# The last two clips multiplied by all experts in place, and the slot stretch interleaved with the two draining turns

**Profiler page.** The page is one execution under the profiler, slowest core; times in us unless marked ns, Lnnn a source line. Parts: engine busy times, 40 slices in busy tenths (PEclk is TensorE's granted clock), DMA queues, the critical chain, the costliest instruction groups (busy, mean ns, idle before and its releaser), DMA issues. The chain is left out here.

```text
span 2738.8 us, 46536 instructions
## 1 busy us (share of the span) xinstructions
PE 2321.3 (85%) x16776; PEld 1321.6 (48%) x16776; DVE 1682.3 (61%) x3372; ACT 1250.3 (46%) x1848; POOL 1551.3 (57%) x1842
## 2 busy tenths in 40 slices
PE   9668999898999999999999899889998898886452
PEld 5334544554455555555555545544554555543341
DVE  2674766666676666666666666666666666664110
ACT  6323545455544454554455454555444545553110
POOL 2343656666666665665665666666666665300477
PEclk9868999999999999999999999999999999997655
DMA  9124401111111111111111111111111111100640
GB/s 219 42 82 128 122 25 32 37 40 40 40 40 40 40 40 39 39 39 39 38 38 33 26 28 27 37 36 36 36 36 36 36 36 36 31 5 4 168 110 12
DMA packets 139922, 134.90 MB, mean 49 GB/s; under 512 B 17489, under 2 KB 134661, under 8 KB 137958
## 3 DMA queue, kind: packets, MB, share of 16 engines
q1 hardware_dynamic: 123494, 123.43, 17.7%
q0 software_dynamic: 16384, 10.90, 1.7%
HBM read 100.91 MB, written 42.85 MB: 52 GB/s over the span
## 5 line engine op out<-in xcount | busy, mean ns | idle before, releaser
L713 POOL TENSOR_SCALAR pick<-kept_iota,place 125x150 f32<-125x150 f32 x1488 | 1243.3, 854 | 80.2 <-PE ps L815 53.0
L743 POOL DMA_INDIRECT slots<-rows,slot x96 | 116.9, 1218 | 872.3 <-DVE slot L1687 777.1
L1410 DVE TENSOR_REDUCE nmax<-ps 100x4 f32<-100x1500 f32 x192 | 329.5, 1716 | 92.8 <-PE ps L830 89.2
L1137 ACT ACTIVATE probt<-ps 125x1200 f32<-125x1200 f32 x192 | 224.7, 1170 | 93.9 <-PE ps L853 89.8
L925 PE MATMUL ps<-cen,f1w 128*128 128x375 f32 x512 | 211.1, 538 | 41.5 <-ACT ff L1177 30.0
L850 PE MATMUL ps<-bq,kt 32*125 32x300 f32 x1536 | 167.3, 508 | 42.1 <-ACT probt L1137 24.5
L1177 ACT ACTIVATE ff<-ps,vec 128x750 f32<-128x750 f32 x128 | 113.4, 886 | 180.2 <-PE ps L925 176.6
L830 PE MATMUL ps<-kt,bq 32*100 32x375 f32 x1536 | 176.4, 529 | 15.9 <-DVE nmax L1410 12.1
L934 PE MATMUL ps<-ff,f2c 128*128 128x375 f32 x512 | 171.7, 477 | 0.0
L925 PEld LDWEIGHTS ps<-cen,f1w 128*128 128x128 f32 x512 | 97.1, 205 | 149.6 <-ACT ff L1177 70.2
L1852 POOL DMA_INDIRECT out<-done,ids x128 | 127.6, 997 | 58.4 <-issue 36.2
(11 more groups left out here) (303 smaller groups left out, 4562.0 us busy)
## 6 DMA issues: line engine op xcount, KB each, us to landing
spread<-place_scratch SPq DMA_DIRECT2D x64, 585.9 KB
spread<-place_scratch SPq DMA_DIRECT2D x64, 293.0 KB
slots<-empty SPq DMA_DIRECT2D x8, 1950.0 KB, 21.0
held<-slots SPq DMA_DIRECT2D x16, 975.0 KB
p_xin<-in_x SPq DMA_DIRECT2D x32, 336.0 KB
xin<-in_x SPq DMA_DIRECT2D x32, 336.0 KB
out<-rows SPq DMA_DIRECT2D x32, 187.5 KB
out<-done,ids POOLq DMA_INDIRECT x128, 2.2
```

Of the source, the lines that this page charges most:

```text
L713: last = pool.tensor_scalar(pick[:, c, KTOP * h:KTOP * h + KTOP], kept_iota[0:LC, :], place[:, c, h:h + 1], None, ALU.is_equal)
L743: pool.indirect_dma_start(out=slots_d[:, :], out_offset=bass.IndirectOffsetOnAxis(ap=slot[:, k:k + 1], axis=0), in_=rows[:, k, :], in_offs ...
L1137: act.activation(probt[:, c, :, :], ps[0:LC, 0:NP, 0:PQ], ACT.Exp).then_inc(sA["prob_ready"], 1)
L1410: dve.tensor_reduce(nmax[:, n, m, :], ps[0:QC, 0:NP, 0:LH], AX.X, ALU.max, negate=True)\
```

**Starting point.**

| | kernel before |
|---|---|
| time, median of 3 runs | 2738.34 us |
| time of the profiled execution | 2740.78 us |
| span of the profiled execution | 2738.8 us |
| mean granted TensorE clock | 0.912 |
| busy: TensorE matmul | 2321.3 us (85%) |
| busy: VectorE | 1682.3 us (61%) |
| busy: GpSimd | 1551.3 us (57%) |
| busy: ScalarE | 1250.3 us (46%) |

**Task.**

```
logits = xf @ switch_w.T + switch_b                  # xf: all 32 x 375 tokens, normalised
probs = softmax(logits); route_probs = max(probs); routes = argmax(probs)
oh = one_hot(routes, 16)
pos = cumsum(oh, axis=0)[own expert] - 1             # place in the queue of the expert, over all clips
keep = pos < capacity                                # capacity = int(1.2 * 12000 / 16) = 900
y = einsum('ecd,efd->ecf', buf, expert_w) + expert_b # buf: the kept tokens by expert and place
out = h + where(keep, y[routes, pos], xf) * route_probs
```

**Modification.** Clips 30 and 31 are no longer scattered into the slots. Their tokens are multiplied on the spot by all 16 experts: three tiles of 125 tokens, four products of 512 columns each, and for each of 16 experts one multiply-add on VectorE that adds the product scaled by the token's one-hot entry to its row. A clip's output is stored once that is done; clip 30's part is written into the turn of clip 31, clip 31's comes after it. The stretch over the slots starts once clip 29 is scattered, and is cut into steps (one group per step) that stand between the pieces of the two draining turns in the programs of TensorE, ScalarE and VectorE: twelve steps in each turn, six more beside the products of clip 31, the rest behind them. Three experts' slots are held at a time in place of twelve, the buffers of sums go from four to eight and the turned tiles from three to two, all of them in tiles of the attention that are free by then. GpSimd's indirect writes, 128 as before, follow clip 29's scatter in its program. Turns before the draining ones are as they were.

```diff
+ND = B - 2
...
-        with ExitStack() as part:
-            finish(nc, part, ps, ident, ew_t, slots_d, out, sem, s_in)
...
+    NR, NY, NE = 2, 8, 3
+    held = probt[0:SP_].rearrange("p c j q -> p (c j q)")[:, 0:NE * ST * ROW].rearrange("p (e t w) -> p e t w", e=NE, t=ST)
+    ids = xc[0:SP_].rearrange("p n l -> p (n l)").bitcast(U32)[:, 0:E * ST].rearrange("p (e t) -> p e t", e=E)
+    turned = [one[:, :, :].rearrange("p n l -> p (n l)")[:, 0:4 * SP_] for one in (kt, heads)]
+    done = pick[0:SP_].rearrange("p c q -> p (c q)")[:, 0:NY * 512].rearrange("p (y t d) -> p y t d", y=NY, t=4)
+    own_t = xt[:, 0, :]
+    groups = [(e, 4 * h) for e in range(E) for h in range(ST // 4)]
+    NG = len(groups)
+    loaded, ew_t = v["s_in"][0:NE], v["ew_t"]
...
+    reused = dict(f_turned=(v["s_xt"], B), f_copied=(v["s_xc"], B), f_y_done=(v["s_q"], B), f_sum_ready=(v["s_sq"], B),
...
+    def dispatched(c):
+
+        return min(c, ND) if isinstance(c, int) else c
+
+    def dense(c):
+
+        return isinstance(c, int) and c >= ND
...
+            def load_expert(c, more):
+
+                if c == ND:
+                    sp.wait_ge(sC["scattered"], 16 * NT * ND)
+                    sp.wait_ge(sA["av_done"], B)
+                    more += NE
+                for _ in range(more):
+                    e = next(held_next)
+                    if e >= E:
+                        return
+                    if e >= NE:
+                        sp.wait_ge(*after("f_turned", 2 * (e - NE + 1)))
+                        sp.wait_ge(*after("f_ids_ready", e - NE + 1))
+                        sp.wait_ge(*after("f_sum_ready", 2 * (e - NE + 1)))
+                    sp.dma_start(held[:, e % NE], slots_d[SLOTS * e:SLOTS * e + SLOTS, :].rearrange("(p t) w -> p t w", t=ST))\
+                      .then_inc(loaded[e % NE], 16)
...
+                if dense(c):
+                    load_expert(c, more=(6, E - NE)[c - ND])
+                    sp.wait_ge(*after("dense_done", c - ND + 1))
...
-                if c is not None:
+                if c is not None and not dense(c):
...
-            pool.wait_ge(sC["scattered"], 16 * NT * B)
+            flat = out.rearrange("b t d -> (b t) d")
+            for u, (e, t) in enumerate(groups):
+                pool.wait_ge(*after("f_ids_ready", e + 1))
+                pool.wait_ge(*after("f_sum_ready", u + 1))
+                for k in range(4):
+                    pool.indirect_dma_start(out=flat, out_offset=bass.IndirectOffsetOnAxis(ap=ids[:, e, t + k:t + k + 1], axis=0),
+                                            in_=done[:, u % NY, k, :], in_offset=None, bounds_check=B * T - 1,
+                                            oob_is_err=False).then_inc(s_out[u % NY], 16)
+            for k in range(NY):
+                pool.wait_ge(s_out[k], 64 * NG // NY)
...
+            def turn_rows(u):
+
+                e, t = groups[u]
+                pe.wait_ge(*is_loaded(e))
+                pe.wait_ge(sA["ao_ready"], B)
+                if u >= NR:
+                    pe.wait_ge(*after("f_copied", u - NR + 1))
+                for k in range(4):
+                    last = pe.transpose(ps[:, u % NR, SP_ * k:SP_ * k + SP_], held[:, e % NE, t + k, 0:D],
+                                        ident[0:SP_, 0:SP_])
+                last.then_inc(sF["f_turned"], 1)
+
+            def expert(u):
+
+                e, t = groups[u]
+                pe.wait_ge(*after("f_copied", u + 1))
+                if u >= NR:
+                    pe.wait_ge(*after("f_sum_ready", u - NR + 1))
+                for k in range(4):
+                    last = pe.matmul(ps[0:SP_, 2 + u % NR, 128 * k:128 * k + 128], turned[u % NR][:, SP_ * k:SP_ * k + SP_],
+                                     ew_t[:, 128 * e:128 * e + 128], start=True, stop=True)
+                last.then_inc(sF["f_y_done"], 1)
+
+            step = itertools.count()
+
+            def slots_step(n=1):
+
+                for _ in range(n):
+                    u = next(step)
+                    if u < NG:
+                        turn_rows(u)
+                    if 0 < u <= NG:
+                        expert(u - 1)
+
+            def turn_own(c):
+
+                pe.wait_ge(sC["rows_ready"], c + 1)
+                for k in range(NT):
+                    last = pe.transpose(ps[:, 7, LC * k:LC * k + LC], rows[:, k, 0:D], ident[0:LC, 0:LC])
+                last.then_inc(sF["own_turned"], 1)
+
+            def all_experts(c, part):
+
+                pe.wait_ge(*after("own_copied", c - ND + 1))
+                pe.wait_ge(sB["pooled_ready"], B)
+                k = part // 2
+                for n in range(2 * (part % 2), 2 * (part % 2) + 2):
+                    u = 4 * NT * (c - ND) + 4 * k + n
+                    if u >= 2:
+                        pe.wait_ge(*after("all_added", u - 1))
+                    pe.matmul(ps[0:LC, 4 + n % 2, :], own_t[:, LC * k:LC * k + LC], ew_t[:, 512 * n:512 * n + 512],
+                              start=True, stop=True).then_inc(sF["all_done"], 1)
+
             def turn(a, b, c, more=True):
                 A, Bb, C = a is not None, b is not None, c is not None
+                Z, Y = dense(c), dense(c) and c > ND
+                if Y: turn_own(c - 1)
                 if C: c_center(c, 0)
                 if A: keys(a)
                 if A: queries_values(a)
                 if C: c_variance(c, 0)
+                if Y: all_experts(c - 1, 0)
                 if Bb: center1(b)
                 if A: mean_out(a)
                 if A: gather(a)
                 if Bb: variance(b, 1)
+                if Z: slots_step(1)
                 if A: scores(a, 0)
                 if C: project(c)
+                if Y: all_experts(c - 1, 1)
                 if C: c_widen(c, 0)
+                if Y: all_experts(c - 1, 2)
+                if Z: slots_step(1)
                 if A: scores(a, 1)
                 if Bb: widen(b, 0)
                 if A: scores(a, 2)
                 if C: c_widen(c, 1)
+                if Y: all_experts(c - 1, 3)
+                if Z: slots_step(1)
...
                 if C: turn_scaled(c)
+                if Z: slots_step(1)
                 if A: turned_scores(a, 1)
                 if C: scan_sum(c)
+                if Z: slots_step(1)
...
+            turn_own(B - 1)
+            for part in range(2 * NT):
+                all_experts(B - 1, part)
+                slots_step()
+            slots_step(NG + 1)
...
+            def slots_step(n=1):
+
+                for _ in range(n):
+                    u = next(step)
+                    if u < NG:
+                        act.wait_ge(*after("f_turned", u + 1))
+                        if u >= NR:
+                            act.wait_ge(*after("f_y_done", u - NR + 1))
+                        act.activation(turned[u % NR], ps[:, u % NR, 0:4 * SP_], ACT.Copy).then_inc(sF["f_copied"], 1)
+
+            def copy_own(c):
+
+                act.wait_ge(*after("own_turned", c - ND + 1))
+                act.wait_ge(sA["x_kept"], B)
+                if c > ND:
+                    act.wait_ge(*after("all_done", 4 * NT))
+                act.activation(own_t, ps[:, 7, 0:T], ACT.Copy).then_inc(sF["own_copied"], 1)
...
+            copy_own(B - 1)
+            slots_step(NG)
...
+            def slots_step(n=1):
+
+                for _ in range(n):
+                    u = next(step) - 1
+                    if u < 0 or u >= NG:
+                        continue
+                    e, t = groups[u]
+                    if t == 0:
+                        dve.wait_ge(*is_loaded(e))
+                        dve.tensor_copy(ids[:, e, :], held[:, e % NE, :, 2 * D]).then_inc(sF["f_ids_ready"], 1)
+                    dve.wait_ge(*after("f_y_done", u + 1))
+                    if u >= NY:
+                        dve.wait_ge(s_out[u % NY], 64 * (u // NY))
+                    dve.tensor_tensor(done[:, u % NY, :, :], ps[0:SP_, 2 + u % NR, :].rearrange("p (t d) -> p t d", t=4),
+                                      held[:, e % NE, t:t + 4, D:2 * D], ALU.add).then_inc(sF["f_sum_ready"], 1)
+
+            def add_experts(c, part):
+
+                dve.wait_ge(sC["base_ready"], c + 1)
+                k = part // 2
+                for n in range(2 * (part % 2), 2 * (part % 2) + 2):
+                    u = 4 * NT * (c - ND) + 4 * k + n
+                    dve.wait_ge(*after("all_done", u + 1))
+                    for j in range(4):
+                        ins = dve.scalar_tensor_tensor(out=rows[:, k, D:2 * D], in0=ps[0:LC, 4 + n % 2, 128 * j:128 * j + 128],
+                                                       scalar=oh[:, k, 4 * n + j:4 * n + j + 1], in1=rows[:, k, D:2 * D],
+                                                       op0=ALU.mult, op1=ALU.add)
+                        if j < 3:
+                            ins.then_inc(sF["dense_step"], 1)
+                            dve.wait_ge(*after("dense_step", 3 * u + j + 1))
```

(118 more changed lines are left out.)

**After the run.** New time over old: 0.9682, so faster.

| | before | after |
|---|---|---|
| time, median of 4 runs | 2740.45 us (2737.69 to 2745.54) | 2652.06 us (2649.28 to 2658.05) |
| ratio to before, 95% interval | | 0.9682 (0.967 to 0.9693) |
| span of the profiled execution | 2738.8 us | 2649.5 us |
| mean granted TensorE clock | 0.912 | 0.939 |

A forecast was written before the change was run, and what follows sets the result against it. Before, GpSimd's indirect writes bound the end; after, supply through the draining turns would: draining ends 2605 us, plus 37 and 3 gives 2645, plus 13 and 8 gives 2666 us, range 2636 to 2712.

The forecast's parts named there:

- what bounds the end before: End of the kernel before: GpSimd's issue of 128 indirect writes, 0.997 us each plus 0.30 us of issue, 166 us in one row.
- the floor: GpSimd's writes after the change: start about 2465 us, plus 166 and 3, so no end before about 2635 us.
- TensorE's chain sets the end: Draining turns and clip 31's products: supply slower than the writes' floor, draining ends 2605 us, products and steps 2645 us.
- the terms of the chain: Draining turns: 2445 + 104 + 52 + 21 + 15 - 32 = 2605 us; TensorE's group price 2.65 us, estimated 1.7 at high clock.
- Twenty-four steps: Slots' steps standing in the two draining turns: about 52 us added on TensorE.
- The products of 512 columns: Clip 30's twelve products with all experts, in clip 31's turn: four times 0.44 us each, 21 us.
- the first wait for slots: First step of the slots, in the draining turns: waits about 15 us for its slots.
- the six parts behind the turns: After the draining: six parts of two products and a step, 6 x 6.2 = 37 us, then 3 us to turn and copy.
- The 32 us that were to vanish in TensorE's gaps: Draining turns: TensorE's idle time, about 32 us in 100 us, subtracted from the added work.
- the loads behind clip 30's store: Expert loads that wait behind clip 30's store: add about 8 us to the end.
- The way to be slower: Draining turns and end: nothing overlaps, each step a round trip through three engines, end near 2765 us; chance of slower 0.04.
- GpSimd's backlog: After the chain's 2645 us: last two groups' writes and landing 13 us, waiting loads about 8 us.

**Why the prediction was right, and where it was not.**

The prediction was 2666 us with a range of 2636 to 2712 us; 2652.06 us were measured. Its account of what bounds the end before held, one step about the end after did not.

**Main cause: GpSimd's row of indirect writes starts 108 us earlier.** Before, its 128 writes, 0.997 us each and 0.30 us between two, began only after all clips were through. After, they begin 21.8 us behind the first scatter of clip 29 instead of 130.1 us. The row itself becomes 18.6 us longer, 184.9 us for 166.3 us: 16.6 us of gaps in which it waits for sums, 1.9 us of slower writes (1.012 us in the mean). With 1.3 us more from the last write to the end and 0.8 us by which the scatter itself came earlier in the profiled execution, that is 108.3 - 18.6 - 1.3 + 0.8 = 89.2 us, and the spans differ by 2738.8 - 2649.5 = 89.3 us. With the last two clips still treated in place but the slots' steps put behind the draining turns, the first write was back at 2569.64 us and the kernel took 2739.22 us, the time of before (ratio 0.9998, 0.9987 to 1.0009).

The Trainium skill says in "Perfetto Trace Analysis", section "Optimization Strategy", that where the most-contended engine changes over time, interleaving the regimes may help. This case agrees: before, TensorE was the busiest engine of the draining turns (30.7 of the 50 us from 2480 us on, GpSimd 3.9), GpSimd that of the end (72.8 of the last 98 us, TensorE 28.3), and laying one beside the other is the whole gain.

**Right: the floor.** The prediction put the first write at 2465 us and the floor of the row at 2635 us. The first write came at 2459.63 us; with a row of 166.3 us and the 5.0 us behind it the floor was 2631 us, and the measured end lies above it by the 16.6 us of gaps and the 1.9 us of slower writes.

**Wrong: that TensorE's chain sets the end.** The prediction let the draining end at 2605 us, the products of clip 31 at 2645 us, and the last two groups' writes come behind that. Measured, clip 31's base was ready at 2584.40 us (41.0 us later than before, where 56 us were forecast), the products and their multiply-adds ended at 2608.5 us, and the last sum was ready at 2612.28 us, yet its writes began only at 2639.63 us: GpSimd was by then 27 us behind. With the products and multiply-adds of both clips left out, the last sum came 18 us nearer to the scatter and the end only 10.6 us, through closed gaps; with half of the writes left out and all else kept, the kernel took 2630.71 us, and GpSimd's wait for sums rose from 38.3 to 99.4 us. So the end was GpSimd's, and the chain mattered only through the gaps that it left in the row.

**Mis-sized: the terms of the chain.** A group's step cost TensorE (20.7 + 18.7 + 16.7) / 32 = 1.75 us; the forecast had 2.65 us from the stretch before, and 1.7 us as an estimate where the clock was high. Twenty-four steps are then 42 us, not 52. The products of 512 columns took 27.1 / 24 = 1.13 us and not 1.76, so 14 us for a clip and not 21; the first wait for slots was 8.8 us and not 15; the six parts behind the turns took 24.1 us, not 40. But for that estimate, TensorE's prices had been read in the old stretch, at a granted clock of 0.62 (2560 to 2640 us) and 0.52 (from there on), and the new work itself kept TensorE busier: from 2480 to 2530 us it was busy for 39.56 us at a clock of 1.00, where it had been busy for 30.69 us at 0.66. A multiply-add cost more than forecast, 3.05 us for a chain of eight, 0.38 us each for 0.29, but ran mostly beside the products, as assumed. The 32 us that were to vanish in TensorE's gaps come out near 30 us, as an estimate by difference (42 + 14 + 9 and a later wait of 6 us, for turns that grew by 41 us); no run measured this alone.

**Right: the loads behind clip 30's store.** The forecast gave 8 us for the loads of later experts that wait for that store. TensorE stood for 6.4 us at the tenth expert's slots, GpSimd's row had a gap of 7.1 us there, and with the loads of two more experts issued ahead of that store the kernel took 2642.14 us and its end came 5.6 us nearer to the scatter. It is the largest gap within the row.

**The way to be slower**, that nothing overlaps and the end comes near 2765 us (the prediction does not show that sum), did not occur: the two turns took in 24 of the 32 groups, and grew by 41 us.

The two errors partly cancelled: the chain was overrated by 36.5 us (2645 for 2608.5 us), and what follows it, GpSimd's backlog, underrated by 20 us (21 us forecast, 41 us from 2608.5 us to the end of the span). That the forecast came within 14 us of the measured time is in part luck.

**What to carry to other kernels.**

When a stretch behind a loop is bound by one engine at a steady price per instruction, ask how early its first instruction can start: here the end is start plus 128 times 1.30 us plus the gaps in the row and some 5 us behind the last write, and the other engines' work counts only through the start and the gaps. Price the other engines' work at the clock that the new mix will be granted, and compare the time at which the last input is ready with the time at which the busy engine gets to it: where the two lie apart, the chain of waits may lead through an engine whose work can be taken out with less change than its share promises: here the chain from 2430 us on gave 14.4% to the multiply-adds, and taking them and their products out brought the end 10.6 us nearer, through the gaps alone.

**What the runs showed of the hardware that was not expected.**

An indirect write's record says nothing of the data that it moves. In the kernel before, writes took the same 0.99 to 1.00 us from 2640 to 2670 us, where GpSimd's DMA queue moved 0.56 MB, and from 2700 to 2738 us, where it moved 0.25 MB (slots without a token carry a number out of range). In the kernel after the row was solid, a write for 120 slots every 1.30 us, while the DMA engines were busy for 0.05 of the last 39 us. The Trainium skill states in "Perfetto Trace Analysis", section "What 'DMA-bound' means", that an issuing engine's sequencer track that is solid with DMA slices shows the generation of descriptors and not the movement of data; this trace agrees as far as the data go, by those 0.05.

The same writes were slightly slower beside other work: 0.997 us in the mean in the stretch alone, 1.012 us beside the draining turns, single ones up to 1.56 us. What they met there was not tried.

Work added to a half-idle TensorE raised its granted clock enough to be cheaper than its price in the old trace: 1.00 in place of 0.66 between 2480 and 2530 us, that is 2.4 GHz throughout where the mean had lain between the two levels, 1.2 and 2.4 GHz. With the slots' steps in the turns and the products left out, TensorE was busy for 39.09 us of the same window at 1.00; with the products kept and the steps behind the turns, for 34.15 us at 0.79. So the steps alone were enough there.
